# Later softmax transposes, a moved FiLM step and no copy of normalised x in a linear-attention block

## Chip, cores and metric

The kernel runs on one core of a Trainium2 chip. Its engines are TensorE (PE, with its weight loads listed as PEld), VectorE (DVE), ScalarE (ACT), GpSimd (POOL) and SyncE (SP), which issues the loads and stores. The metric is the device time of one execution in microseconds, as the median of three runs.

## What is computed

For two batches of 2048 rows of 512 numbers, with 16 heads of 32 columns (cut from the reference):

```python
xn = layernorm(x, norm_scale, norm_bias)
q, k, v = xn @ Wq + bq, xn @ Wk + bk, xn @ Wv + bv
k = where(mask, -inf, k); v = where(mask, 0, v)
q = softmax(q, over the 32 columns of a head)
k = softmax(k, over the 2048 rows)
attn = einsum('bhse,bhsd->bhed', k, v)
y = einsum('bhtd,bhed->bhte', q, attn)
scale, shift = split(silu(emb) @ film_emb_W + film_emb_b)
h = layernorm(y, film_norm_scale, film_norm_bias) * (1 + scale) + shift
out = x + silu(h) @ film_out_W + film_out_b
```

## The kernel before

The kernel is written engine by engine: each engine has its own program, and semaphores (`wait_ge`, `then_inc`) set the order between them. Within one engine, instructions run in the order written. Matrix products are kept accurate by splitting each operand into a high and a low part and adding three products (`three`, L1071 to L1075): high by high, high by low, low by high. A batch is 16 tiles of 128 rows, and the program goes through four stages for each batch.

**Projections.** SP loads tile i of x into one of two slots of `xs` (`load_p1`, L244). DVE takes mean and variance (`stats`, L688), POOL makes the reciprocal root (`rstd_x`, L347), DVE normalises in place in `xs` (`normalize`, L700, `z_at` L214). PE transposes the tile into PSUM (`transpose_z`, L1088), ACT and DVE split it into high and low part (`zT_high` L487, `zT_low` L706), and PE multiplies it by the weights of k and q (12 matmuls each). ACT also copies the normalised tile to `z32`, where it is kept for the Gram stage (`z_keep`, L493); SP reloads a slot only after this copy and the transposes. DVE adds biases and takes maxima (`k_out`, `q_add`, `q_max`), POOL subtracts the head's maximum (`q_shift`), ACT takes the exponential (`exp_q`, L497), DVE sums, POOL divides (`q_norm`), PE transposes the softmax tile (`transpose_e`, L1120) and ACT moves it out of the bank (`eT_keep`, L502). In this stage PE runs a loop, `Fori`, two tiles a pass (L1173).

**Gram stage.** For each tile PE adds exp(k) transposed times z into four banks (`gram`, L1197, 12 matmuls). ACT takes the exponential (`exp_k`) and copies the high parts (`ek_high`, `z_high`), DVE makes the low part of exp(k) and its running sum (`ek_low`, `sum_ek`), POOL the low part of z and the subtraction of k's maximum two tiles ahead. The softmax tiles 14 and 15 of q are finished inside this stage by DVE, in single steps hung on the loop over Gram tiles (`late_max`, `late_shift`, `late_sum`, `late_norm`, L922 to L942); PE transposes them ahead of Gram tiles 5 and 9 (L1244 to L1247). In the first batch the stage also computes the FiLM row: 16 units of the embedding weight, each loaded by SP, split by ACT (`film_high`) and DVE (`film_low`), and used by two matmuls of PE (`film_rows`, L1215). `film_units` (L205) says which units belong to which Gram tile.

**Attention matrix.** After the last Gram blocks PE multiplies the Gram matrix by the weights of v in four parts (`attn_part`, L1229). In the first batch it transposes the FiLM row, eight small transposes, between parts 1 and 2 (L1270 to L1275), and DVE makes scale and shift from it in five small operations (L957 to L975), ahead of the scaling of the attention matrix (L978 to L989).

**Output.** For each tile: PE's product of softmax tile and attention matrix (`attend`, L1280), DVE's statistics (`y_out`), POOL's reciprocal root, DVE's normalising (`y_norm`), PE's transposes (`transpose_y`), ACT's SiLU with the FiLM scale and shift (`silu`, L646), high and low parts, PE's output product (`project_out`), DVE's residual sum (`result`) and SP's store. PE's code here is written out tile by tile. The first three tiles of the next batch are normalised and projected at the end of this stage.

Of the kernel before, what the change touches and what calls it, by code (L numbers as in the profile page):

```python
# [34 lines left out]
def cond_block(nc, x, emb, mask, ns, nb, wq, bq, wk, bk, wv, bv, wf, bf, fs, fb, wo, bo, out):  # L35
# [13 lines left out]
    with ExitStack() as ctx:  # L49
# [79 lines left out]
        def y_bank(u):  # L129
# [19 lines left out]
        mv_ready, ve_s, rstd_ready, z_ready, z_kept, te_kept = (  # L149
            sem(n) for n in ("mv_ready", "ve_s", "rstd_ready", "z_ready", "z_kept", "te_kept"))  # L150
# [63 lines left out]
        def z_at(b, i, u):  # L214

            return z32[:, i, :] if b and isinstance(i, int) and i < 2 else xs[:, u, :]
# [5 lines left out]
        def _(sp):  # L222
# [18 lines left out]
            for b in range(B):  # L241
                n0 = b * TILES

                def load_p1(i, u):  # L244
                    sp.wait_ge(t_done, n0 + i - 1)
                    sp.wait_ge(z_kept, n0 + i - 1)
                    load_x(b, i, u)
# [27 lines left out]
                for i in range(2):  # L275
                    sp.wait_ge(t_done, n0 + TILES)
                    sp.wait_ge(z_kept, n0 + TILES)
# [173 lines left out]
        def _(act):  # L451
# [32 lines left out]
            for b in range(B):  # L484
# [22 lines left out]
                if b == 0:  # L507
                    zT_high(0, 0)
                    high_parts("k")
                    z_keep(0, 0)  # L510
                    zT_high(1, 1)
                    z_keep(1, 1)
# [3 lines left out]
                    z_keep(2, 0)  # L516
# [6 lines left out]
                    z_keep(3, 1)  # L523
                else:

                    act.wait_ge(yn_ready, n0)
                    z_keep(2, 0)
                    zT_high(2, 0)
                    exp_q(0, 0)
                    z_keep(3, 1)  # L530

                def p1_step(i, u):
# [5 lines left out]
                    z_keep(i + 2, u)  # L538

                for i in range(2, 6):  # L540
                    if b == 0 and i == 2:
                        act.wait_ge(nbsum_s, C - 1)
                        act.wait_ge(cps_done, 1)
                    if b and i == 2:
                        act.wait_ge(ts_done, n0)
                    if b and i == 4:
                        act.wait_ge(sl_ready, b * (TILES - 1))
                        act.wait_ge(o_ready, n0)
                        for slot in range(2):
                            act.wait_ge(out_st[slot], 8 * n0)  # L550
# [52 lines left out]
                for i in range(1, TILES - AHEAD):  # L603
# [32 lines left out]
                def next_zT(i):  # L636
# [3 lines left out]
                    for half, signal in enumerate((z_kept, zTh_ready)):  # L640
# [726 lines left out]
```

## Time and profile before

| | |
|---|---|
| median of 3 runs | 490.25 us (489.56 to 490.88) |
| the profiled execution | 490.64 us, span 488.6 us |
| PE busy | 459.7 us, 94% of the span, 2334 matmuls |
| PEld, DVE, ACT, POOL busy | 376.0, 338.7, 232.8, 279.7 us |
| mean granted TensorE clock | 0.989 of full speed |
| data moved | 34.74 MB, 71 GB/s on average |

The span is the time from the first to the last instruction of the profiled execution. A busy share is a mean over stages with different limits. Ends of matmuls are modelled, so two neighbours overlap in the timeline and the distance between their starts is what one costs.

### The profile page before, as it was taken

The numbers are of one execution on the slowest core, as the hardware profiler recorded it, in microseconds if no ns is written. First come the engines' busy times: TensorE is split into PE (matmuls) and PEld (weight loads), VectorE is DVE, ScalarE is ACT, GpSimd is POOL, SyncE is SP. The second block draws the span as 40 slices with busy tenths as digits, with TensorE's granted clock in tenths as the row PEclk, the third lists the DMA queues.
The fourth block names the chain that finished last, engine by engine and source line by source line (L and its number), as shares of the span: only waits on it lengthen the run. The fifth ranks groups of instructions, "written<-read, shape, count | busy, mean of one in ns | idle before, by whom it ended". The sixth has DMA issues, their size and how long they took to land. (4 is left out here: it accounts for less than half of the span.)

```text
span 488.6 us, 7652 instructions
## 1 busy us (share of the span) xinstructions
PE 459.7 (94%) x2334; PEld 376.0 (77%) x2334; DVE 338.7 (69%) x600; ACT 232.8 (48%) x455; POOL 279.7 (57%) x324
## 2 busy tenths in 40 slices
PE   4988999998999997999999999999989999899997
PEld 2766788886867786888878878888777788788885
DVE  5779988887789625655665788888788642565553
ACT  5873333332677733555543243333456643455553
POOL 2466544446599512877773444444468960487783
PEclk9998999999999998999999999999999999899999
DMA  7701011101123410334341111110100000033333
GB/s 249 270 23 44 26 39 43 43 23 37 49 64 98 143 43 1 108 130 130 129 152 65 43 44 43 43 43 21 43 1 1 2 0 0 23 130 129 130 129 109
DMA packets 19396, 34.74 MB, mean 71 GB/s; under 512 B 2572, under 2 KB 2600, under 8 KB 19368
## 3 DMA queue, kind: packets, MB, share of 16 engines
q1 hardware_dynamic: 19352, 34.38, 21.4%
q8 instruction: 15, 0.25, 0.2%
q14 instruction: 13, 0.11, 0.1%
q10 hardware_dynamic: 16, 0.00, 0.0%
HBM read 25.99 MB, written 8.39 MB: 70 GB/s over the span
## 5 line engine op out<-in xcount | busy, mean ns | idle before, releaser
L658 ACT ACTIVATE z<-PS,filmB,filmA 128x128 f32<-128x128 f32 x128 | 48.8, 457 | 62.5 <-PE PS L1079 62.5
L361 POOL TENSOR_TENSOR exp_q<-exp_q,rq 128x512 f32<-128x512 f32 x28 | 29.5, 1052 | 72.1 <-DVE rq L741 72.1
L500 ACT ACTIVATE exp_q<-eq 128x512 f32<-128x512 f32 (+1 forms) x32 | 20.2, 633 | 77.5 <-PE PS L1079 57.4
L1073 PE MATMUL PS<-Wk_high,zT_high 128*128 128x512 f32 x128 | 54.5, 426 | 0.1
L396 POOL TENSOR_TENSOR z_low<-z,z_high 128x512 fp32r<-128x512 f32 x32 | 45.3, 1422 | 15.3 <-ACT z_high L576 15.2
L1073 PE MATMUL PS<-Wo_high,ek_high 128*128 128x512 f32 x128 | 53.8, 420 | 0.2 <-DVE ek_low L1042 0.2
L1073 PE MATMUL PS<-Wq_high,zT_high 128*128 128x512 f32 x128 | 52.7, 412 | 0.0
L1075 PE MATMUL PS<-Wk_high,zT_low 128*128 128x512 f32 x128 | 51.4, 402 | 0.0
L1074 PE MATMUL PS<-Wk_low,zT_high 128*128 128x512 f32 x128 | 51.1, 399 | 0.0
L1073 PE MATMUL PS<-ek_high,z_high 128*128 128x512 f32 x128 | 51.0, 399 | 0.0
L1075 PE MATMUL PS<-Wo_high,ek_low 128*128 128x512 f32 x128 | 50.8, 397 | 0.0
L1074 PE MATMUL PS<-Wo_low,ek_high 128*128 128x512 f32 x128 | 50.5, 394 | 0.0
L1075 PE MATMUL PS<-Wq_high,zT_low 128*128 128x512 f32 x128 | 50.3, 393 | 0.0
L1074 PE MATMUL PS<-Wq_low,zT_high 128*128 128x512 f32 x128 | 50.0, 391 | 0.0
L1075 PE MATMUL PS<-ek_high,z_low 128*128 128x512 f32 x128 | 50.0, 390 | 0.0
L1074 PE MATMUL PS<-ek_low,z_high 128*128 128x512 f32 x128 | 49.9, 390 | 0.0
L1010 DVE TENSOR_TENSOR z<-PS,z 128x512 f32<-128x512 f32 x32 | 22.1, 691 | 38.6 <-PE PS L1075 38.5
L424 POOL TENSOR_TENSOR ek_low<-z,ek_high 128x512 fp32r<-128x512 f32 x28 | 36.1, 1290 | 19.3 <-ACT ek_high L672 19.3
L402 POOL TENSOR_TENSOR k<-k,k_max_rows 128x512 f32<-128x512 f32 x28 | 38.6, 1383 | 7.2 <-ACT k_max_rows L594 7.2
L432 POOL TENSOR_TENSOR z<-xs,bo_rows 128x512 f32<-128x512 f32 x32 | 41.2, 1289 | 1.8 <-DMA xs<-in_x 1.7
L356 POOL TENSOR_TENSOR eq<-eq,q_max 128x512 f32 (+1 forms) x28 | 29.7, 1060 | 20.0 <-DVE q_max L733 20.0
L1287 PE MATMUL PS<-attnT,eq 128*128 128x128 f32 x256 | 35.9, 285 | 2.2 <-DVE attnT L989 2.1
(137 smaller groups left out, 1064.2 us busy)
## 6 DMA issues: line engine op xcount, KB each, us to landing
xs<-in_x SPq DMA_DIRECT2D x62, 256.0 KB, 2.7
out<-z SPq DMA_DIRECT2D x32, 256.0 KB, 2.1
z<-in_L_cond_film_emb_W SPq DMA_DIRECT2D x16, 256.0 KB, 2.7
k<-in_L_cond_Wk SPq DMA_DIRECT2D x4, 256.0 KB, 4.8
k<-in_L_cond_Wq SPq DMA_DIRECT2D x4, 256.0 KB, 7.0
eq<-in_L_cond_Wv SPq DMA_DIRECT2D x1, 1024.0 KB, 7.8
eq<-in_L_cond_film_out_W SPq DMA_DIRECT2D x1, 1024.0 KB, 7.2
z<-in_x SPq DMA_DIRECT2D x2, 256.0 KB, 2.7
```

The source lines that it names most:

```text
L356: g.tensor_tensor(heads(eq[:, i, :]), heads(eq[:, i, :]), per_head(qm[:, u, :]), ALU.subtract).then_inc(qsub_s, 1)
L361: g.tensor_tensor(heads(es[:, :]), heads(es[:, :]), per_head(rq[:, u, :]), ALU.mult).then_inc(en_ready, 1)
L396: g.tensor_tensor(z_l[:, i % RING, :], z32[:, i, :], z_h[:, i % RING, :].bitcast(F32), ALU.subtract).then_inc(zl_ready, 1)
L402: g.tensor_tensor(k32[:, i, :], k32[:, i, :], M_sb[:, :], ALU.subtract).then_inc(ks_ready, 1)
L424: g.tensor_tensor(ek_l[:, u, :], s32[:, u, :], ek_h[:, u, :].bitcast(F32), ALU.subtract).then_inc(sl_ready, 1)
L432: g.tensor_tensor(xb[:, u, :], xs[:, u, :], bo_b[:, :], ALU.add).then_inc(xb_ready, 1)
L658: a.activation(s32[:, u, cols], PS[:, T_BANK[u], cols], ACT.Silu, bias=filmB[:, c, b:b + 1], scale=filmA[:, c, b:b + 1]).then_inc(silu_rea ...
L1010: v.tensor_tensor(ob[:, u, :], PS[:, 5 + 2 * u, :], xb[:, u, :], ALU.add).then_inc(o_ready, 1)
L1073: nc.tensor.matmul(out_ps, lh, rh, start=start, stop=False)
L1074: nc.tensor.matmul(out_ps, lh, rl, start=False, stop=False)
L1075: return nc.tensor.matmul(out_ps, ll, rh, start=False, stop=stop)
L1287: last = nc.tensor.matmul(y_bank(u)[:, j, :], eq[:, i, j * P:(j + 1) * P], R32[:, j, :], start=True, stop=True)
```

## The change

Four things are changed. First, `normalize` reads x in `xs` and writes its result to the kept place in `z32`; `z_keep` is gone from ACT, PE transposes from `z32`, and SP reloads a slot when `z_ready` says that DVE has read it. The waits that stood in front of some copies on ACT (that the places in `z32` are free of their earlier use) stand on DVE in the second batch, ahead of its loop. PE's loop of the projection stage is written out. Second, PE transposes softmax tiles 14 and 15 ahead of Gram tiles 6 and 10, ACT's moves go one tile later as well, and DVE's `late_sum` of tile 15 goes into the step of its `late_norm`. Third, the FiLM units are spread otherwise: units 0 to 7 on Gram tiles 2 to 9, the others in pairs on tiles 10 to 13. Fourth, the eight FiLM transposes stand behind the first `attend`, and DVE's five operations on them behind the first `y_out`. ACT also copies the next batch's first tiles in one piece and not in two halves.

```diff
         def film_units(i):
-            if 3 <= i <= 8:
-                return [i - 3]
-            return [6 + 2 * (i - 9), 7 + 2 * (i - 9)] if 9 <= i <= 13 else []
+            if 2 <= i <= 9:
+                return [i - 2]
+            return [8 + 2 * (i - 10), 9 + 2 * (i - 10)] if 10 <= i <= 13 else []
...
                 def load_p1(i, u):
-                    sp.wait_ge(t_done, n0 + i - 1)
-                    sp.wait_ge(z_kept, n0 + i - 1)
+                    sp.wait_ge(z_ready, n0 + i - 1)
                     load_x(b, i, u)
...
-                def z_keep(i, u):
-                    act.wait_ge(z_ready, n0 + i + 1)
-                    a.activation(z32[:, i, :], xs[:, u, :], ACT.Copy).then_inc(z_kept, 1)
...
                     if i == 2:
                         exp_q(TILES - 2, 0)
-                    if i == 6:
+                    if i == 7:
                         eT_keep(TILES - 2, 1)
                         exp_q(TILES - 1, 1)
-                    if i == 10:
+                    if i == 11:
                         eT_keep(TILES - 1, 1)
...
-                v.tensor_scalar(z_at(b, i, u), z_at(b, i, u), mv[:, slot, 0:1], rstd[:, slot:slot + 1],
+                v.tensor_scalar(z32[:, i, :], x_at(b, i, u), mv[:, slot, 0:1], rstd[:, slot:slot + 1],
                                 ALU.subtract, ALU.mult).then_inc(z_ready, 1)
...
+                if b:
+                    dve.wait_ge(ts_done, n0)
+                    dve.wait_ge(sl_ready, b * (TILES - 1))
+                    for slot in range(2):
+                        dve.wait_ge(out_st[slot], 8 * n0)
                 with dve.Fori(2 if b == 0 else 1, TILES // 2 - 1) as pair:
...
                     elif i == 5:
                         late_shift(TILES - 1, 1)
-                    elif i == 7:
+                    elif i == 8:
                         late_sum(TILES - 1, 1)
-                    elif i == 8:
                         late_norm(TILES - 1, 1)
...
-                with pe.Fori(2, TILES // 2 - 1) as pair:
-                    for u in range(2):
-                        p1_step(pair * 2 + u, u)
+                for i in range(4, TILES - 2):
+                    p1_step(i, i % 2)
...
                 for i in range(TILES - 2):
-                    if i == 5:
+                    if i == 6:
                         transpose_e(TILES - 2, 0, 7)
-                    if i == 9:
+                    if i == 10:
                         transpose_e(TILES - 1, 1, 7)
...
                 gram_block(j, 3, False, True).then_inc(g_done, 1)
-                if b == 0:
-                    for c in range(2 * C):
-                        last = nc.tensor.transpose(PS[:, 5, c * 2 * B:(c + 1) * 2 * B],
-                                                   film[:, c // C, (c % C) * P:(c % C + 1) * P],
-                                                   ident[0:2 * B, 0:2 * B])
-                    last.then_inc(filmT, 1)
                 attn_part(2)
                 attn_part(3)
...
                 attend(0, 0)
+                if b == 0:
+                    for c in range(2 * C):
+                        last = nc.tensor.transpose(PS[:, 5, c * 2 * B:(c + 1) * 2 * B],
+                                                   film[:, c // C, (c % C) * P:(c % C + 1) * P],
+                                                   ident[0:2 * B, 0:2 * B])
+                    last.then_inc(filmT, 1)
                 attend(1, 1)
```

How the change moves instructions shows at three places. A row is an instruction with what it writes and reads; in brackets is what it waits for. Line numbers of the changed kernel are its own.

PE in the first batch, from the last Gram block to the first transposes of the output stage, before (L1272 are the FiLM transposes, L1238 the attention parts, L1287 the product `attend`):

```order
L1073 MATMUL PS<-ek_high,z_high 128x512
L1074 MATMUL PS<-ek_low,z_high 128x512
L1075 MATMUL PS<-ek_high,z_low 128x512
L1272 MATMUL PS<-ident,z 128x4 x8
L1238 MATMUL PS<-z,Wv_scaled 128x128 x8
L1287 MATMUL PS<-attnT,eq 128x128 x8
L1079 MATMUL PS<-ident,z 128x128 x4
```

and now:

```order
L1051 MATMUL PS<-ek_high,z_high 128x512
L1052 MATMUL PS<-ek_low,z_high 128x512
L1053 MATMUL PS<-ek_high,z_low 128x512
L1215 MATMUL PS<-z,Wv_scaled 128x128 x8
L1258 MATMUL PS<-attnT,eq 128x128 x4
L1289 MATMUL PS<-ident,z 128x4 x8
L1258 MATMUL PS<-attnT,eq 128x128 x4
L1057 MATMUL PS<-ident,z 128x128 x4
```

The attention parts now follow the last Gram block directly, and the eight small transposes stand between the first and the second `attend`.

ACT in the first batch, Gram tiles 2 and 3, before (L500 is the exponential of softmax tile 14, L585 the high part of a FiLM unit, L576 and L572 the high parts of z and exp(k), L565 the exponential of k):

```order
L565 ACTIVATE PS<-k 128x512 [waits acc_s,ks_ready]
L500 ACTIVATE exp_q<-eq 128x512 [waits te_done,qsub_s]
L576 ACTIVATE z_high<-z 128x512 [waits g_done]
L572 ACTIVATE ek_high<-PS 128x512 [waits ek_ready,g_done]
L565 ACTIVATE PS<-k 128x512 [waits acc_s,ks_ready]
L585 ACTIVATE zT_high<-z 128x512 [waits q_done,wf_in_0]
L576 ACTIVATE z_high<-z 128x512 [waits g_done]
L572 ACTIVATE ek_high<-PS 128x512 [waits ek_ready,g_done]
```

and now:

```order
L542 ACTIVATE PS<-k 128x512 [waits acc_s,ks_ready]
L494 ACTIVATE exp_q<-eq 128x512 [waits te_done,qsub_s]
L562 ACTIVATE zT_high<-z 128x512 [waits q_done,wf_in_0]
L553 ACTIVATE z_high<-z 128x512 [waits g_done]
L549 ACTIVATE ek_high<-PS 128x512 [waits ek_ready,g_done]
L542 ACTIVATE PS<-k 128x512 [waits acc_s,ks_ready]
L562 ACTIVATE zT_high<-z 128x512 [waits q_done,wf_in_1]
L553 ACTIVATE z_high<-z 128x512 [waits g_done]
```

Unit 0 has moved from tile 3 to tile 2, right behind the exponential of tile 14, and unit 1 to tile 3; each is ahead of the high parts of its tile.

DVE in the first batch, Gram tiles 7 and 8, before (L891 is the low part of a FiLM unit, L879 and L887 the low part and the sum of exp(k), L737, L741 and L919 the sum, its reciprocal and the normalising of softmax tile 15):

```order
L891 TENSOR_TENSOR zT_low<-z,zT_high 128x512 [waits wf_high]
L879 TENSOR_TENSOR ek_low<-PS,ek_high 128x512 [waits g_done,ekh_s]
L887 TENSOR_TENSOR colbuf<-PS,colbuf 128x512 [waits acc_s]
L737 TENSOR_REDUCE q_sum<-exp_q 128x16 [waits eq_ready]
L741 RECIPROCAL rq<-q_sum 128x16 [waits qsum_s]
L891 TENSOR_TENSOR zT_low<-z,zT_high 128x512 [waits wf_high]
L879 TENSOR_TENSOR ek_low<-PS,ek_high 128x512 [waits g_done,ekh_s]
L887 TENSOR_TENSOR colbuf<-PS,colbuf 128x512 [waits acc_s]
L919 TENSOR_TENSOR exp_q<-exp_q,rq 128x512 [waits rq_s]
```

and now:

```order
L871 TENSOR_TENSOR zT_low<-z,zT_high 128x512 [waits wf_high]
L859 TENSOR_TENSOR ek_low<-PS,ek_high 128x512 [waits g_done,ekh_s]
L867 TENSOR_TENSOR colbuf<-PS,colbuf 128x512 [waits acc_s]
L871 TENSOR_TENSOR zT_low<-z,zT_high 128x512 [waits wf_high]
L859 TENSOR_TENSOR ek_low<-PS,ek_high 128x512 [waits g_done,ekh_s]
L867 TENSOR_TENSOR colbuf<-PS,colbuf 128x512 [waits acc_s]
L711 TENSOR_REDUCE q_sum<-exp_q 128x16 [waits eq_ready]
L715 RECIPROCAL rq<-q_sum 128x16 [waits qsum_s]
L899 TENSOR_TENSOR exp_q<-exp_q,rq 128x512 [waits rq_s]
```

The sum of tile 15 and its reciprocal have left tile 7 and stand in tile 8 directly ahead of the normalising.

## Rows read from the trace of the kernel before

**Rows 1.** Page, parts 1 and 2: busy times, and granted clock in 40 slices.

```profile
PE 459.7 (94%) x2334; PEld 376.0 (77%) x2334; DVE 338.7 (69%) x600; ACT 232.8 (48%) x455; POOL 279.7 (57%) x324
...
PEclk9998999999999998999999999999999999899999
```

**Rows 2.** Windows: loop, output start, output stage; columns as its head row says.

```profile
core 0: us, PE busy (x) PEld busy (x) DVE busy (x) ACT busy (x) POOL busy (x), PEclk, DMA share, GB/s
80.00:100.00 20.00, 20.00 (x101) 16.47 (x100) 16.69 (x33) 6.71 (x12) 8.99 (x13) 1.00 0.16 48
190.60:194.00 3.40, 3.40 (x15) 3.05 (x15) 2.37 (x6) 2.57 (x8) 0.74 (x2) 0.52 0.00 0
220.00:240.00 20.00, 20.00 (x119) 17.30 (x118) 10.98 (x20) 10.28 (x25) 15.84 (x21) 1.00 0.40 132
```

**Rows 3.** PE's waits: waited for, us in total, times, longest.

```profile
PE PS L1079 <- DVE exp_q L919: 3.2, 3, 1.2
```

**Rows 4.** Timeline, second batch, Gram stage: start, length, what, idle before.

```profile
376.24 0.66 PE L1079 MATMUL PS<-ident,exp_q 128*128 128x128 f32 x4 [1.14 <-DVE exp_q L919]
...
384.76 0.68 DVE L737 TENSOR_REDUCE q_sum<-exp_q 128x16 f32<-128x512 f32 x1
...
387.48 1.44 DVE L919 TENSOR_TENSOR exp_q<-exp_q,rq 128x512 f32<-128x512 f32 x1
...
388.97 0.66 PE L1079 MATMUL PS<-ident,exp_q 128*128 128x128 f32 x4 [1.17 <-DVE exp_q L919]
```

**Rows 5.** Timeline, first batch, Gram tiles 2 to 6.

```profile
132.45 0.63 ACT L500 ACTIVATE exp_q<-eq 128x512 f32<-128x512 f32 x1 [2.23 <-DVE eq L910]
...
133.85 0.39 PE L1073 MATMUL PS<-ek_high,z_high 128*128 128x512 f32 x1
...
135.92 0.87 DVE L891 TENSOR_TENSOR zT_low<-z,zT_high 128x512 fp32r<-128x512 f32 x1
...
141.47 1.76 DVE L891 TENSOR_TENSOR zT_low<-z,zT_high 128x512 fp32r<-128x512 f32 x1
...
141.60 0.66 PE L1079 MATMUL PS<-ident,exp_q 128*128 128x128 f32 x4 [0.91 <-DVE exp_q L919]
...
146.25 0.69 DVE L891 TENSOR_TENSOR zT_low<-z,zT_high 128x512 fp32r<-128x512 f32 x1 [1.22 <-ACT zT_high L585]
```

**Rows 6.** Timeline, first batch, FiLM step and start of the output stage.

```profile
182.44 0.65 PE L1272 MATMUL PS<-ident,z 4*128 4x4 f32 x8
...
183.02 2.05 PE L1238 MATMUL PS<-z,Wv_scaled 128*128 128x128 f32 x16
...
183.13 0.17 DVE L962 TENSOR_TENSOR film_cols<-PS,vec_c 128x16 f32<-128x16 f32 x1 [1.48 <-PE PS L1272]
...
183.82 0.17 DVE L974 TENSOR_TENSOR filmB<-filmB,film_cols 128x8 f32<-128x8 f32 x1
...
184.07 1.28 ACT L658 ACT_TABLE_LOAD   x1 [0.92 <-DVE filmB L974]
...
188.37 0.18 DVE L996 BATCH_NORM_AGGREGATE mean_var<-bn_parts 128x2 f32<-128x6 f32 x1
...
189.55 0.81 DVE L1001 TENSOR_SCALAR z<-PS,mean_var,rstd 128x512 f32<-128x512 f32 x1 [1.00 <-POOL rstd L418]
...
190.42 0.85 PE L1079 MATMUL PS<-ident,z 128*128 128x128 f32 x4 [1.97 <-DVE z L1001]
...
191.30 0.46 ACT L658 ACTIVATE z<-PS,filmB,filmA 128x128 f32<-128x128 f32 x1 [5.95 <-PE PS L1079]
```

**Rows 7.** Groups by line, then timeline of the first batch, projection tiles 3 and 4.

```profile
L495 ACT ACTIVATE z<-xs 128x512 f32 (+1 forms) x30 | 18.7, 625 | 5.2 <-DVE xs L703 5.1
...
41.61 0.58 ACT L505 ACTIVATE eq<-PS 128x512 f32<-128x512 f32 x1
...
42.96 0.63 ACT L495 ACTIVATE z<-xs 128x512 f32<-128x512 f32 x1 [0.77 <-DVE xs L703]
...
43.50 2.17 ACT L475 ACTIVATE Wo_high<-eq 128x512 fp32r<-128x512 f32 x4
...
48.30 0.65 PE L1079 MATMUL PS<-ident,exp_q 128*128 128x128 f32 x4 [0.33 <-POOL exp_q L361]
```

More of the change, by code:

```diff
@@ L148, in cond_block @@
             sem(n) for n in ("mneg_s", "emb_ready", "film_row", "filmT", "film_ready"))
-        mv_ready, ve_s, rstd_ready, z_ready, z_kept, te_kept = (
-            sem(n) for n in ("mv_ready", "ve_s", "rstd_ready", "z_ready", "z_kept", "te_kept"))
+        mv_ready, ve_s, rstd_ready, z_ready, te_kept = (
+            sem(n) for n in ("mv_ready", "ve_s", "rstd_ready", "z_ready", "te_kept"))
         t_done, zTh_ready, zTl_ready = sem("t_done"), sem("zTh_ready"), sem("zTl_ready")
@@ L275, in _ @@
                 for i in range(2):
-                    sp.wait_ge(t_done, n0 + TILES)
-                    sp.wait_ge(z_kept, n0 + TILES)
+                    sp.wait_ge(z_ready, n0 + TILES)
                     load_x(b, i, i)
@@ L537, in p1_step @@
                     eT_keep(i - 2, u)
-                    z_keep(i + 2, u)
                 for i in range(2, 6):
[L541 to L550, printed above, removed]
                     p1_step(i, i % 2)
@@ L638, in next_zT @@
                     act.wait_ge(t_done, n0 + TILES + i + 1)
-                    for half, signal in enumerate((z_kept, zTh_ready)):
-                        cols = slice(half * C // 2, (half + 1) * C // 2)
-                        a.activation(zT_h[:, i, cols, :],
-                                     PS[:, 4 + i, half * D // 2:(half + 1) * D // 2].rearrange("p (c t) -> p c t", t=P),
-                                     ACT.Copy).then_inc(signal, 1)
+                    a.activation(zT_h[:, i, :, :], PS[:, 4 + i, :].rearrange("p (c t) -> p c t", c=C),
+                                 ACT.Copy).then_inc(zTh_ready, 1)
                 def silu(i, u):
@@ L695, in stats @@
                     x_arrived(dve, b, i, u, False)
-                v.bn_stats(bst[:, slot, :], z_at(b, i, u))
+                v.bn_stats(bst[:, slot, :], x_at(b, i, u))
                 dve.drain()
@@ L1021, in _ @@
                 y_out(0, 0)
+                if b == 0:
+                    dve.wait_ge(filmT, 1)
+                    fT = PS[:, 5, 0:2 * C * 2 * B].rearrange("p (c k b) -> p c k b", k=2, b=B)
+                    v.tensor_tensor(filmT_s[:, :, :], fT[:, :, 0, :],
+                                    bf_c.unsqueeze(2).broadcast_to([P, 2 * C, B]), ALU.add).then_inc(film_out, 1)
+                    dve.wait_ge(film_out, 1)
+                    v.tensor_tensor(filmT_s[:, :, :], filmT_s[:, :, :], fT[:, :, 1, :], ALU.add).then_inc(film_out, 1)
+                    dve.wait_ge(film_out, 2)
+                    v.scalar_tensor_tensor(out=filmA[:, :, :], in0=filmT_s[:, 0:C, :], scalar=1.0,
+                                           in1=fs_c.unsqueeze(2).broadcast_to([P, C, B]), op0=ALU.add,
+                                           op1=ALU.mult).then_inc(film_ready, 1)
+                    v.scalar_tensor_tensor(out=filmB[:, :, :], in0=filmT_s[:, 0:C, :], scalar=1.0,
+                                           in1=fb_c.unsqueeze(2).broadcast_to([P, C, B]), op0=ALU.add,
+                                           op1=ALU.mult).then_inc(film_out, 1)
+                    dve.wait_ge(film_out, 3)
+                    v.tensor_tensor(filmB[:, :, :], filmB[:, :, :], filmT_s[:, C:2 * C, :],
+                                    ALU.add).then_inc(film_ready, 1)
                 y_norm(0, 0)
@@ L1090, in transpose_z @@
                 need(pe, zTl_ready, b * TILES + i - 1)
-                transposes(4 + u, z_at(b, i, u)).then_inc(t_done, 1)
+                transposes(4 + u, z32[:, i, :]).then_inc(t_done, 1)
             pe.wait_ge(ident_s, 2)
@@ L1315, in _ @@
                 attend(0, 0)
+                if b == 0:
+                    for c in range(2 * C):
[3 more added lines that the diff above has]
+                    last.then_inc(filmT, 1)
                 attend(1, 1)
```

25 lines of the change are left out of this document (1 added, 24 removed).

## Prediction

> **What bounds the kernel now.** I read the page's busy shares first: TensorE (PE) works 94% of the span and no other engine more than 69% [rows 1]. So a change pays only where PE stands still or runs at its lower clock. The second row of that group is the granted clock in forty slices: it is full almost everywhere, with single dips. The windows come next: in the projection loop (80 to 100 us) and in the output stage (220 to 240 us) PE is busy for 20.00 of 20.00 us [rows 2]. There, a copy removed from ScalarE (ACT) or a transfer that starts earlier buys nothing. What is left is a list of single PE waits, and the list of waits names one group that the change aims at: 3.2 us in three waits for the vector engine's (DVE) normalised softmax tile, line L919 [rows 3]. The timeline then gives the place of each.
>
> **Part 1, second batch, the two softmax tiles moved behind one more Gram tile.** PE waited 1.14 us at 376.24 for tile 14 and 1.17 us at 388.97 for tile 15 [rows 4]. Between them (from 376.24 to 388.97 - 1.17 = 387.80) lie one set of transposes and four Gram tiles, 11.56 us, so about 2.8 us a Gram tile with 0.4 us for the transposes. Tile 14: PE now does one more Gram tile before it asks, 2.8 us against 1.14 us, and its operands are two tiles ahead. The wait goes whole: -1.1. Tile 15: everything is 1.14 us earlier; PE would begin Gram tile 9 at 387.80 - 1.14 = 386.66 and ask at 389.4. DVE now has the sum (0.68 us at 384.76 in the row, plus a short reciprocal, together 0.9 us) in the same step as the normalising, so that one starts at 387.48 - 1.14 + 0.9 = 387.24 and ends 1.44 us later at 388.7, 0.7 us in time. -1.2. What could be late next is DVE's low part of Gram tile 11, right behind it on DVE; PE wants that only a Gram tile after the transposes, 2.8 us later. Together **-2.3**; bounds: -2.3 if all goes, -1.1 if the second wait stays whole.
>
> **Part 2, first batch, the same move and FiLM weight units one tile earlier.** The wait of 0.91 us at 141.60 goes in the same way [rows 5]. But unit 0 now stands behind Gram tile 2 and not 3. Its chain: ACT's exponential of tile 14 starts at 132.45 and takes 0.63; the unit's high part follows (ACT copies of this size take the same), to about 133.6; DVE's low part then takes 0.69 where POOL leaves it alone (146.25), so 134.3. PE is free at 133.85, where Gram tile 3 began before: a new wait of 0.5 us. Units 1 to 3 must now be split by DVE one tile sooner too, into the stretch where it also has the maximum, sum and normalising of the late softmax tiles. Per tile DVE has some 0.7 + 0.7 us for the low part and the column sum, 0.7 to 0.9 for a late step, and 0.9 for the unit (135.92): 3.2 us. PE takes 2.8 + 0.5 with one unit. They run level, and I put 0.2 us of waiting on each of the three units. Waits removed: 0.91; added: 0.5 + 0.6. Sum **+0.2**. Bounds: only the first new wait, 0.5 - 0.91 = -0.4; or each of three units as long as the slowest one in the trace, 1.76 us at 141.47 with POOL subtracting beside it, 0.85 us more each: 0.5 + 2.6 - 0.9 = +2.2. I stay near the lower end, since the low part at 135.92, nearest in place, took 0.87.
> The Trainium skill's page "GPSIMD Engine Reference", section 1 (Specifications), says that GpSimd shares its SBUF interfaces with VectorE and contends with DVE instructions that have two SBUF inputs, which speaks against putting these units where POOL is busiest. The trace has both cases, 0.69 and 1.76; if the rule held for all three units, the sum would be that of the upper bound.
> Units 8 and 9 stay at Gram tile 10, but tile 15 is now transposed just ahead of it, and unit 8 waits until ACT has moved that tile out of the bank. ACT gets there after five copies of 0.5 to 0.6 us counted from the end of Gram tile 9, 3.4 us; PE has a unit, the transposes and a Gram tile to do, 3.7 us. Cost nothing, cover 0.3 us.
>
> **Part 3, FiLM transposes behind the first output product.** They hold PE from 182.44 to 183.02 in front of the last two attention parts [rows 6], on the chain attention parts, DVE scaling, first product. Taken out: **-0.6**. In their new place PE stood idle anyway, waiting 1.97 us until 190.42. DVE's five small FiLM operations (183.13 to 183.99, 0.86 us) now follow the first product's statistics (end 188.55) and fit into the 1.00 us for which DVE waits there for POOL's reciprocal root, until 189.55. ACT's table load, which waits for the last of them, moves from 184.07 to about 189.4 - 0.6 and lasts 1.28, to 190.1; the first SiLU wants it at 191.30 - 0.6 = 190.7. Cover 0.6 us; if DVE were later than that, the excess would go on the path. Bounds: -0.6 and 0.
>
> **Part 4, normalised x straight to its kept place.** Thirty ACT copies go, 18.7 us of ACT time [rows 7], and the normalising writes the same 512 columns elsewhere. Nearly all of it lies beside a PE that is busy throughout [rows 2]: nothing. At the start of batch 1 PE waits for ACT through POOL once: the output weight's high parts at 43.50 stand right behind a copy at 42.96 that had itself waited for DVE. Without it they follow ACT's move at 41.61, so start about 1.3 us sooner, POOL is free sooner, and PE's 0.33 us wait at 48.30 goes: **-0.3**. The same shift moves POOL's subtractions onto other DVE operations, so the bounds are -1.2 and +0.6. The loads of x now wait for one semaphore; they never were what DVE waited for past the first tile. DVE's new waits in batch 2 are for the last store of batch 1; in the loop's place they are met long before. Unrolling PE's loop: 0, as PE has no idle time in the loop.
>
> **Sum**: -2.3 + 0.2 - 0.6 - 0.3 = -3.0 us. The profiled execution took 490.64 us (span 488.6 and 2.0 around it), 0.39 over the median of 490.25. Against the median that gives 487.2 us.
>
> **Rivals.**
> A, the clock stays up. After the 1.97 us wait at 190.42 PE ran from 190.60 to 194.00 at 0.52 of full clock, so mostly at its lower level of 1.2 GHz and not at 2.4 GHz [rows 2, 6]; after the waits of 1.14 and 1.17 us the page shows no dip [rows 1, 4]. In the changed kernel the FiLM transposes cut that idle piece to 1.3 us, near the waits that cost no clock. If it stays up, the first output chunk and the transposes ahead of it, about 1.7 us at the lower clock, take half: -0.9 more, 486.3 us. Against it: the trace has no wait of PE between 1.2 and 1.97 us, so no row tells where the clock begins to fall.
> The skill's page "TensorE: Matmul & The Clock Gate", Part 1, says that the gate's window of activity runs free of the program, so that the place of a switch moves; by that rule this could go either way from a shift of 0.6 us alone.
> B, the waits only change owner. Units 1 to 3 take DVE as long as its slowest one, and PE waits for them where it waited for the softmax tile: part 2 at +2.2 in place of +0.2, 489.2 us. For it: DVE and POOL are both busy in this stretch and one unit did take 1.76 us. Against: the second batch has no FiLM units, and its 2.3 us stay.
> C, slower: the unrolled loop. PE's projection code is now straight-line, ten steps a batch in place of five passes of a loop. If fetching it held PE by more than 3.0/20 = 0.15 us a step, the whole gain would be gone; at 0.25 us a step the time is 492.2 us. Against: the output stage's PE code is straight-line already and shows 20.00 of 20.00 us busy [rows 2].
> D, the change does less than it says: tile 15's wait stays, as its chain ends 0.7 us before PE asks; a single contended DVE operation more would use that. +1.2 at most, 488.4 us.
>
> **How the numbers follow.** Forecast 0.55; A 0.13; B 0.15; C 0.06; D 0.11. A measurement of this kernel can tell about 0.3% (1.5 us) from no change, so faster means below 488.8. The forecast, A and D (with few of their edges above it) and the lighter part of B make faster 0.79; the heavier part of B and the edges make the same 0.14; C and what I don't see make slower 0.07. The range: down by the lower bounds of parts 2 and 4 and A together, -0.6 - 0.9 - 0.9 = -2.4 from the forecast at most, of which I take 1.9: 485.3; up to B: 489.3.
>
> **What would show it.** In the changed profile: the waits on L919's tile gone or below 0.3 us in batch 2; a new wait of about 0.5 us in front of the first FiLM unit, after Gram tile 2; the two last attention parts following the last Gram block without a break; the table load ending before the first SiLU; the copies gone from ACT and the projection loop's PE steps as long as before. The prediction is wrong if PE waits for L891's successor by more than 1.5 us in sum, if the PE steps of the projection grow, or if the table load sits on the path.

## The result, and the profile after

The changed kernel takes 485.44 us (484.29 to 487.2, 4 runs) against 490.56 us (489.56 to 492.14, 4 runs) of the kernel before, measured beside it: a ratio of 0.9891, interval 0.9869 to 0.9913. On the 490.25 us of the table above that is 484.9 us, faster by about 1.1%. The direction was forecast, the size was not: 487.2, with 485.3 as the lower end.

The page of the changed kernel, its span, PE's row and the granted clock [rows 1]:

```profile
span 482.7 us, 7534 instructions
...
PE 456.5 (95%) x2334; PEld 373.7 (77%) x2334; DVE 339.5 (70%) x600; ACT 216.3 (45%) x423; POOL 279.9 (58%) x324
...
PEclk9998999999999999999999999999999999999999
```

PE has the same 2334 matmuls in a span shorter by 5.9 us. The clock row has one 8 behind the start, in the fourth slice; before there were three, in slices 4, 16 and 35. So this one execution exaggerates: part of the 5.9 us is the clock, and the medians differ by 5.1 us. The experiments take the two apart. Parts 1 to 4 below are numbered as in the prediction.

The list of waits no longer has the normalised softmax tile (it was 3.2 us [rows 3]); grown in it, from 0.2 us, is DVE's low part in the output product, most of it in the last tile:

```profile
PE PS L1051 <- DVE ek_low L1020: 1.0, 2, 0.8
```

Timeline of PE in the second batch's Gram stage, around softmax tile 14 and at tile 15 (start, length, what; nothing in brackets means no idle time before it) [rows 4]:

```profile
374.17 0.39 PE L1053 MATMUL PS<-ek_high,z_low 128*128 128x512 f32 x1
374.40 0.60 PE L1057 MATMUL PS<-ident,exp_q 128*128 128x128 f32 x4
374.76 0.48 PE L1051 MATMUL PS<-ek_high,z_high 128*128 128x512 f32 x1
...
385.76 0.60 PE L1057 MATMUL PS<-ident,exp_q 128*128 128x128 f32 x4
```

Both sets of transposes follow a Gram matmul 0.23 us behind its start, like any other matmul. The first batch has two waits in front of FiLM units, and DVE's late step behind which the second one stands [rows 5]:

```profile
132.99 0.39 PE L1200 MATMUL PS<-zT_high,emb_high_low 128*4 128x512 f32 x1 [0.37 <-DVE zT_low L871]
...
153.06 1.78 DVE L899 TENSOR_TENSOR exp_q<-exp_q,rq 128x512 f32<-128x512 f32 x1
154.77 1.77 DVE L871 TENSOR_TENSOR zT_low<-z,zT_high 128x512 fp32r<-128x512 f32 x1
...
156.59 0.40 PE L1200 MATMUL PS<-zT_high,emb_high_low 128*4 128x512 f32 x1 [0.48 <-DVE zT_low L871]
```

The first is unit 0, as forecast (0.37 us for 0.5). The second is unit 7 at Gram tile 9: its low part on DVE stands behind the late sum and the normalising of softmax tile 15, and both took 1.8 us where DVE needs 0.7 undisturbed.

Around the FiLM transposes of the first batch, PE and ACT [rows 6]:

```profile
185.21 0.65 PE L1289 MATMUL PS<-ident,z 4*128 4x4 f32 x8
...
187.09 1.28 ACT L632 ACT_TABLE_LOAD   x1 [5.51 <-DVE filmB L997]
...
188.13 0.66 PE L1057 MATMUL PS<-ident,z 128*128 128x128 f32 x4 [1.19 <-DVE z L960]
...
188.83 0.46 ACT L632 ACTIVATE z<-PS,filmB,filmA 128x128 f32<-128x128 f32 x1 [0.45 <-PE PS L1057]
```

The table load ends at 188.37, 0.46 us ahead of the first SiLU, which waits for PE: it was off the path with a cover of 0.46 us where 0.6 was forecast.

At the end of the span there is a wait that was not there before, 0.81 us; POOL's last residual sum and DVE's last low part run side by side:

```profile
474.61 1.29 POOL L430 TENSOR_TENSOR z<-xs,bo_rows 128x512 f32<-128x512 f32 x1 [2.58 <-DMA xs<-in_x]
...
474.71 1.74 DVE L1020 TENSOR_TENSOR ek_low<-z,ek_high 128x512 fp32r<-128x512 f32 x1 [1.52 <-ACT ek_high L646]
...
476.50 0.50 PE L1051 MATMUL PS<-Wo_high,ek_high 128*128 128x512 f32 x1 [0.81 <-DVE ek_low L1020]
```

### The profile page after: what moved, and what is told of

It is laid out like the page before. It is cut to its first block and busy times, and to the rows that moved or that the text cites. A ratio compares the mean times of both kernels' runs of the same rounds, so it can differ in the third digit from the quotient of the medians.

```text
span 482.7 us, 7534 instructions
## 1 busy us (share of the span) xinstructions
PE 456.5 (95%) x2334; PEld 373.7 (77%) x2334; DVE 339.5 (70%) x600; ACT 216.3 (45%) x423; POOL 279.9 (58%) x324
## 5 line engine op out<-in xcount | busy, mean ns | idle before, releaser
L1057 PE MATMUL PS<-ident,z 128*128 128x128 f32 x256 | 39.5, 278 | 10.1 <-DVE z L677 4.8
L1057 PEld LDWEIGHTS PS<-ident,z 128*128 128x128 f32 x256 | 31.4, 142 | 19.8 <-DVE z L677 6.9
L488 ACT ACTIVATE zT_high<-PS 128x512 fp32r<-128x512 f32 x30 | 17.9, 597 | 57.6 <-PE PS L1057 57.6
```

What stands on the lines that cost most here:

```text
L488: a.activation(zT_h[:, u, :, :], PS[:, 4 + u, :].rearrange("p (c t) -> p c t", c=C), ACT.Copy).then_inc(zTh_ready, 1)
L1057: last = nc.tensor.transpose(PS[:, bank, c * P:(c + 1) * P], src[:, c * P:(c + 1) * P], ident[:, :])
```

## Experiments

All were measured in five rounds, each beside the kernel before on the same chip (one chip for e1 to e4, others for e5 to e8, e9 to e12 and e13 to e16); a ratio is to that kernel. "Filled" kernels are meant to hold PE's clock up with products that nobody reads.

**The two kernels again (e1, e2).** No edit. Theory 1 of their expectations: whether the clock falls behind a wait of 2 us changes from execution to execution. Theory 2: the program sets it.

> The kernel before, unchanged, timed again. In the profile before, PE fell to about half its clock three times behind a wait of 2 us (at 44, 191 and 419 us, mean clock 0.989); in the changed one it never did (0.996), although two of the three waits are as long. Theory 1 (whether the clock falls behind a 2 us wait is a matter of the moment of the run, not of the program): some runs of this kernel show a mean clock near 0.996 and are about 2.5 us shorter, and its runs spread over some 3 us. Theory 2 (the clock falls in this program and not in the changed one): every run has a clock near 0.989 and 489.5 to 491 us.

> The changed kernel, timed again. Theory 1: some runs have a clock near 0.986 to 0.99 and lie near 487, others 0.996 and near 484.5, in shares like those of the kernel before; run by run at equal clock it is 3 to 3.5 us below the kernel before. Theory 2: nearly all runs have 0.996 and about 484.5.

Before: 490.83 us, ratio 1.0006 (0.9991 to 1.0022). After: 485.51 us, 0.9905 (0.9882 to 0.9927). The mean granted clock of the kernel before was 0.988 to 0.993 in each of 37 executions; of the changed kernel's ten (with the four above) it was 0.986 in one, 0.988 in one, 0.992 in two, 0.996 in five, 0.999 in one, and time mostly went with it: 487.2 us at 0.986, 486.3 at 0.988, 484.3 to 484.8 for four of the five at 0.996. In the kernel before it did not: the nine executions at 0.992 took 489.1 to 489.5 us, the fourteen at 0.993 took 490.9 to 491.7, and what parts these two groups is not shown. So the fall of the clock does vary within one program (theory 1), though the program shifts how often (theory 2). Neither settles how much of the gain it is. One statement of the first expectation is wrong: in the changed kernel's profile the clock fell too, to 0.50 between 44 and 46 us; that is the 8 in the fourth slice.

**Parts 1 and 2 alone, part 3 alone, part 4 alone (e3, e4, e5).** The kernel before with the hunks of the diff named; e3:

```diff
-            if 3 <= i <= 8:
-                return [i - 3]
-            return [6 + 2 * (i - 9), 7 + 2 * (i - 9)] if 9 <= i <= 13 else []
+            if 2 <= i <= 9:
+                return [i - 2]
+            return [8 + 2 * (i - 10), 9 + 2 * (i - 10)] if 10 <= i <= 13 else []
...
-                    if i == 5:
+                    if i == 6:
                         transpose_e(TILES - 2, 0, 7)
...
```

e4 moves only the `if b == 0:` blocks with `filmT` behind `attend(0, 0)` on PE and `y_out(0, 0)` on DVE; e5 has only `normalize` into `z32`, without `z_keep` and with PE's loop written out.

> The kernel before with parts 1 and 2 of the change alone: the two softmax tiles one Gram tile later, the FiLM units and ACT's moves with them. By the steps of the prediction: 2.3 us less in the second batch, 0.2 more in the first, so -2.1. By the timeline of the changed kernel: 2.7 less in the second and 0.3 less in the first batch, so -3.0 at equal clock. Theory 2 for the clock leaves it where the kernel before has it, if this part is not what moved it.

> The kernel before with the FiLM transposes and their five DVE operations behind the first output product, alone. -0.6 at equal clock by the prediction. If filling the 2 us wait of the first output stage is what keeps the clock up there (rival A), the dip near 191 us is gone in all runs and it is -1.5; the dips near 44 and 419 us stay.

> Only part 4 of the change: normalised x written straight to its kept place, no copies on ScalarE, PE's projection loop written out. The forecast's theory: -0.3 us (490.2 against 490.5), by PE's 0.33 us wait at 48.30 alone. Rival, from the trace of the changed kernel, where PE reaches the transposes of 52.55 us already at 51.19: the subtraction on POOL and DVE's normalising behind it also come earlier, the waits of 0.33 and 0.84 us shrink together, -1.2 us (489.3), and the rest of the batch keeps it. If the gain beyond the forecast were the clock alone, this kernel is within 0.5 us of the one before.

e3: 487.89 us, 0.9947 (0.9927 to 0.9968). e4: 488.57 us, 0.9975 (0.9956 to 0.9993). e5: 490.01 us, 0.9985 (0.9967 to 1.0004). By the ratios the three gains are 2.6, 1.2 and 0.7 us and add up to 4.6, but each interval is a microsecond wide on either side; e5 can't tell -0.3 from -1.2 and is inconclusive. In e4 the clock did not simply stay up where the FiLM transposes now stand: its twelve executions had 0.985 to 0.999, and in the profiled one it was 0.58 from 187 to 190 us.

**The clock held up (e6, e7).** Matmuls of 128x512 into a bank that the next transposes overwrite, in front of the three waits of PE of about 2 us (six each; three at the one that the FiLM transposes already shorten; the edit of e6):

```diff
+            def fill(bank, n):
+                for _ in range(n):
+                    nc.tensor.matmul(PS[:, bank, :], Wh["k"][:, 0, 0:P], Wh["k"][:, 0, :], start=True, stop=True)
...
+                fill(T_BANK[0], 3 if b == 0 else 6)
                 transpose_y(0, 0)
```

> The changed kernel with idle PE filled by products that nobody reads: six 128x512 matmuls (0.23 us apart, 1.4 us) ahead of the normalising wait at 42.75 us, three ahead of the wait for the first transposes of the first output stage, six in the second. Theory that the clock falls behind the 2 us waits in some executions and costs time: granted clock 0.996 or more in every run, no fallen slice behind these three places, times near the shortest of the changed kernel (484.3 to 484.7) and closer together. Theory that the fall of the clock has nothing to do with these waits, or is hidden by the waits behind it: same time as the changed kernel (485.5) with the same spread, or slower by up to 1 us by the filling itself.

> The kernel before with the same filling, six matmuls at each of the three waits. With the clock held in both, what is left between this kernel and the filled changed kernel is the change in waits alone. Theory that the extra gain is mostly in the waits: the difference stays 4 us or more (this kernel 488.8 to 489.5). Theory that the extra gain (2 us over the forecast) is the clock: the difference falls to the forecast's 3.0 us, and this kernel comes to 487.5 or below.

After, filled: 484.02 us, 0.9877 (0.9857 to 0.9896), clock 0.999 or 1.0 in every execution. Before, filled: 489.36 us, 0.9971 (0.9957 to 0.9984), 0.997 or 1.0. By the ratios filling gave 1.4 us to the kernel before and 0.7 to 1.4 to the changed one, and between the two filled kernels lie 4.6 us (5.3 by their medians), against 4.7 to 5.3 unfilled. By these ratios the clock has 0.1 to 0.7 us of the difference, but each ratio's interval is about a microsecond on either side.

The traces are finer. In the kernel before, PE's transposes at 42.98 and 52.55 us are 9.57 us apart although the clock was at 0.50 between 44 and 46; with the clock held up they are 9.57 us apart as well, since PE waits for DVE at the second (43.42 and 52.99). There the fall costs nothing. From the first output product to the second Gram stage the unfilled profiles took 171.46 us (before) and 170.47 (changed), the filled ones 170.61 and 170.49: there the fall cost the kernel before 0.85 us. From the second batch's first output product to the engines' last instruction it was 71.35 and 71.41 against 70.57 and 70.43: the kernel before lost 0.8 us by the clock, and the changed one about as much with its new wait at the end (0.81 us). **So most of the gain beyond the forecast is not the clock.** It is in the waits, and two filled traces, free of fallen clock, show where.

The filled kernel before, rows of PE at the stage borders:

```profile
32.16 0.66 PE L1079 MATMUL PS<-ident,exp_q 128*128 128x128 f32 x4 [0.77 <-POOL exp_q L361]
...
52.99 0.66 PE L1079 MATMUL PS<-ident,xs 128*128 128x128 f32 x4 [0.86 <-DVE xs L703]
...
119.67 0.66 PE L1079 MATMUL PS<-ident,colbuf 128*128 128x128 f32 x4 [1.04 <-DVE colbuf L724]
...
122.34 0.66 PE L1079 MATMUL PS<-ident,colbuf 128*128 128x128 f32 x4 [0.61 <-DVE colbuf L866]
...
186.55 2.20 PE L1292 MATMUL PS<-attnT,eq 128*128 128x128 f32 x15 [1.07 <-DVE attnT L989]
...
357.16 0.65 PE L1079 MATMUL PS<-ident,colbuf 128*128 128x128 f32 x4 [0.62 <-DVE colbuf L866]
...
414.40 2.31 PE L1292 MATMUL PS<-attnT,eq 128*128 128x128 f32 x16 [1.07 <-DVE attnT L989]
```

and the filled changed kernel:

```profile
31.65 0.65 PE L1057 MATMUL PS<-ident,exp_q 128*128 128x128 f32 x4 [0.77 <-POOL exp_q L359]
...
51.43 0.66 PE L1057 MATMUL PS<-ident,z 128*128 128x128 f32 x4 [1.05 <-DVE z L677]
...
118.14 0.66 PE L1057 MATMUL PS<-ident,colbuf 128*128 128x128 f32 x4 [1.07 <-DVE colbuf L698]
...
120.80 0.66 PE L1057 MATMUL PS<-ident,colbuf 128*128 128x128 f32 x4 [0.62 <-DVE colbuf L846]
...
184.11 1.42 PE L1263 MATMUL PS<-attnT,eq 128*128 128x128 f32 x8 [1.07 <-DVE attnT L948]
...
354.60 0.65 PE L1057 MATMUL PS<-ident,colbuf 128*128 128x128 f32 x4 [0.62 <-DVE colbuf L846]
...
409.09 2.31 PE L1263 MATMUL PS<-attnT,eq 128*128 128x128 f32 x16 [1.07 <-DVE attnT L948]
```

From the first row to the second 20.83 us became 19.78; the projection loop (second to third) stayed, 66.68 and 66.71; the first Gram stage with the attention matrix (fourth to fifth) went from 64.21 to 63.31; the second one from 57.24 to 54.49. The first rows themselves, 0.51 us apart, are no part of the gain: in the profiles of either kernel and its variants they lie anywhere from 31.1 to 32.3 us.

**Each part alone, filled (e9, e10, e11).** The fills of e7 in e5, e3 and e4 (three in place of six behind the moved FiLM transposes).

> Part 4 alone, with the idle PE filled as in the filled kernel before (489.4 us), so that the clock stays up. Theory that part 4 is where the forecast was too small: the transposes of the sixth tile's normalised x come 1.0 to 1.3 us sooner than in the filled kernel before (there at 52.99 us, the one ahead of it 9.57 us earlier at 43.42), nothing behind it changes, time 488.1 to 488.4. Rival, the forecast's -0.3 us: 489.1.

> Parts 1 and 2 alone, filled. Theory that a wait costs PE more than the trace prints as idle, since the modelled end of the matmul ahead of it lies some 0.16 us behind the start of the next one when nothing waits: second batch's Gram stage -2.7 us and first batch's -0.3 us, together -3.0 (486.4 against the filled 489.4). Rival, the forecast's terms as printed: -2.3 + 0.2 = -2.1 (487.3).

> Part 3 alone, filled, with three filling matmuls and not six ahead of the first output stage's transposes, where the FiLM transposes now stand. Forecast: -0.6 us (488.8 against the filled 489.4) with the clock held. Rival, that the -1.2 us measured for this part without filling was more than the clock: 488.2.

e9: 488.07 us, 0.9946 (0.9928 to 0.9963). e10: 486.17 us, 0.991 (0.9891 to 0.9929). e11: 489.29 us, 0.997 (0.9956 to 0.9985). Rows of PE, part 4 alone:

```profile
31.51 0.66 PE L1059 MATMUL PS<-ident,exp_q 128*128 128x128 f32 x4 [0.76 <-POOL exp_q L359]
...
51.30 0.66 PE L1059 MATMUL PS<-ident,z 128*128 128x128 f32 x4 [1.07 <-DVE z L677]
```

parts 1 and 2 alone:

```profile
122.49 0.66 PE L1078 MATMUL PS<-ident,colbuf 128*128 128x128 f32 x4 [0.63 <-DVE colbuf L866]
...
186.49 2.20 PE L1291 MATMUL PS<-attnT,eq 128*128 128x128 f32 x15 [1.07 <-DVE attnT L988]
...
357.02 0.66 PE L1078 MATMUL PS<-ident,colbuf 128*128 128x128 f32 x4 [0.62 <-DVE colbuf L866]
...
411.51 2.31 PE L1291 MATMUL PS<-attnT,eq 128*128 128x128 f32 x16 [1.07 <-DVE attnT L988]
```

part 3 alone:

```profile
122.36 0.66 PE L1077 MATMUL PS<-ident,colbuf 128*128 128x128 f32 x4 [0.62 <-DVE colbuf L866]
...
185.85 1.41 PE L1284 MATMUL PS<-attnT,eq 128*128 128x128 f32 x8 [1.07 <-DVE attnT L968]
...
481.10 0.50 PE L1071 MATMUL PS<-Wo_high,ek_high 128*128 128x512 f32 x1 [0.70 <-DVE ek_low L1040]
```

| stretch of PE | filled before | the part alone | all four | measured | forecast |
|---|---|---|---|---|---|
| softmax transposes at 32 us to sixth tile's z | 20.83 | 19.79 (part 4) | 19.78 | -1.04 | -0.3 |
| first Gram stage, FiLM units | 64.21 | 64.00 (part 2) | | -0.21 | +0.2 |
| the same stretch, FiLM transposes | 64.21 | 63.49 (part 3) | 63.31 | -0.72 | -0.6 |
| second Gram stage | 57.24 | 54.49 (part 1) | 54.49 | -2.75 | -2.3 |

The four add up to -4.7 us. Part 3's run was not faster than e7 (489.29 against 489.36) although its trace is 0.7 us ahead up to the last tile: there the wait of 0.70 us gives it back, as the 0.81 us do in the changed kernel. In seven of its twelve executions the clock was also at 0.997 or less, so its median carries both. By its median e11 missed the forecast of -0.6; e9 and e10 came within 0.2 us of their theories and not near the forecast.

**Units where they were (e8).** The changed kernel with `film_units` as before.

> The changed kernel with the FiLM units spread as before (units 0 to 5 on Gram tiles 3 to 8, then pairs from tile 9). Theory that moving them one tile earlier costs what the trace shows (waits of 0.37 us for unit 0 and 0.48 us for unit 8): 0.4 to 0.9 us faster than the changed kernel, 484.6 to 485.1. Rival: pairs on tile 9, ahead of the transposes of softmax tile 15 and beside DVE's late steps, make PE wait there instead: same or slower, 485.5 to 486.5.

485.78 us (483.81 to 487.83), 0.9913 (0.9884 to 0.9941): not to be told from the changed kernel. Its trace has no wait for unit 0, but 0.68 us at Gram tile 9 in place of 0.48, so the earlier spread neither costs nor gives by what can be told here. (The wait of 0.48 us that the expectation gives to unit 8 is unit 7's.)

**DVE's order at tile 9 (e12).** On the filled changed kernel:

```diff
                         late_sum(TILES - 1, 1)
+                        for n in film_units(9) if b == 0 else ():
+                            film_low(n)
                         late_norm(TILES - 1, 1)
```

with unit 7 left out of its old place.

> The filled changed kernel, and on DVE the low part of FiLM unit 7 moved between the two late steps of softmax tile 15, where it stood behind both. Theory that PE's wait of 0.48 us at Gram tile 9 is for that order on DVE: the wait goes, the transposes of tile 15 behind it come just in time, 483.5 us against 484.0. Rival: the two operations run 1.8 us each whichever comes first, and the wait moves from unit 7 to the transposes of tile 15: 484.0.

484.36 us (483.18 to 484.84), 0.9873 (0.9854 to 0.9892). The wait is gone from the trace (from 120.22, the row that answers to 120.80 in e6, to the first output product at 183.12 PE takes 62.90 us against 63.31), but the medians of e6 and e12 don't tell it: the expected 483.5 us did not come.

**The end put in order (e13 to e16).** POOL's last residual sum waits for DVE's last low part:

```diff
+                        if i == TILES - 1:
+                            pool.wait_ge(sl_ready, (b + 1) * (TILES - 1))
                         residual(i, i % 2)
```

e13 is this on e7, e14 on e11, e15 on e6, e16 on e12; in e14 to e16 the moved FiLM transposes have four fills behind them.

> The filled kernel before, and POOL's last residual sum made to wait for DVE's last low part, so that the two no longer run side by side. Theory that DVE's subtraction makes no headway while POOL's sum runs: the last low part takes 0.69 us in every run, the time is 489.0 to 489.4 and its spread is less than the filled kernel's 1.8 us. Rival: the spread comes from the start of the kernel alone and stays.

> Part 3 alone on top of the same, with four filling matmuls behind the moved FiLM transposes. Theory that the 0.7 us of the trace are real and only the end hid them: 0.6 to 0.7 us below the steady kernel before. Rival: the gain is taken back in another wait, same time within 0.2 us.

> The filled changed kernel with the same order at the end. Theory that the four parts are worth -1.1 (part 4), -0.3 (part 2), -0.7 (part 3), -2.7 (part 1) and add up: 4.8 us below the steady kernel before, 484.3. Rival, the forecast's terms: 3.0 us below it, 486.2.

> The same with DVE's low part of FiLM unit 7 between the two late steps of softmax tile 15. In the trace of the run without the new end the wait of 0.48 us at Gram tile 9 was gone and no other had come: 0.4 to 0.6 us below the steady changed kernel, 483.8. Rival: the order matters only in some runs, same time within 0.2 us.

e13: 488.84 us (488.53 to 489.04), 0.997 (0.9961 to 0.9978). e14: 488.54 us (487.68 to 489.71), 0.9967 (0.9951 to 0.9983). e15: 484.73 us (484.35 to 484.95), 0.9887 (0.987 to 0.9904). e16: 484.47 us (483.75 to 484.86), 0.9882 (0.9864 to 0.99). In the profiled runs of all four the last low part takes 0.69 us, and no wait is left in the last tile. The twelve executions of e13 lie within 0.5 us, those of e7 within 1.8. That speaks for the end as the source of most of e7's spread, as expected. The medians show no gain for the changed kernel (e15 and e16 against e6 and e12). e13 and e15 differ by 4.1 us. That is more than the forecast's 3.0 and less than the 4.8 expected; e15's trace shows a reason. At the start of batch 1 it gained 0.60 us in place of 1.04 (31.44 to 52.34 in e13, 32.12 to 52.42 in e15: 20.90 and 20.30 us), as POOL, now earlier, met another DVE operation there and DVE had to wait:

```profile
43.21 2.54 POOL L333 TENSOR_TENSOR Wo_low<-eq,Wo_high 128x512 fp32r<-128x512 f32 x2 [1.68 <-ACT Wo_high L475]
...
44.52 1.78 DVE L700 TENSOR_TENSOR colbuf<-colbuf,k 128x512 f32<-128x512 f32 x1
```

In e9 the same sum on DVE took 0.68 us, and the POOL pair 3.15 in place of 2.54. Of the nine profiles with part 4, six have 19.76 to 19.79 us for this stretch and three (e5, e15, e16) 20.30 or 20.31; of the nine without it, eight have 20.83 to 20.90. So part 4 is worth about 1.1 us or 0.55 there, and what decides between them is not shown. Part 3 in e14 is not resolved by its median: four of its eight executions had a clock of 0.996; the two at 1.0 took 487.68 and 487.75 us, 0.8 us under the fastest of e13. Its profiled execution keeps part 3's 0.72 us (63.49 for 64.21) and loses 0.55 at the start of batch 1 (21.45 for 20.90): behind a wait of 1.91 us at 47.74 that no fill covers, PE ran at a clock of 0.50 from 50 to 52 us.

All filled versions of the change beat both kernels by their medians: e6 484.02, e12 484.36, e16 484.47, e15 484.73 us against 485.4 to 485.5 of the change alone. The intervals of the ratios overlap, so the step from the change to e16 (about 1 us) is likely and not shown; e16 has no end wait and no wait for unit 7, but is only 0.26 us below e15, less than the 0.4 to 0.6 expected.

## Why the prediction was off

**The frame held.** PE bounds the kernel, and only single waits were worth anything: the loop is 66.7 us in all filled traces, with 30 copies fewer on ACT and PE's loop written out. Rival C (slower by fetching the unrolled loop) is refuted by that row, D by the two transposes without a wait, B by units 1 to 3, which show none at all.

**Part 4, the step that failed most.** I followed the copy that goes to PE's next wait only (0.33 us at 48.30, "-0.3"), and put what lies behind it into the bounds, -1.2 to +0.6. It is -1.04. The 0.33 us was also the wrong size: PE had just run at half its clock (0.50 between 44 and 46 us) and came late to that wait; with the clock held up it is 1.90 us, and 0.59 with part 4. The chain, in the filled kernel before, ACT, POOL, DVE and that wait of PE:

```profile
43.94 2.18 ACT L475 ACTIVATE Wo_high<-eq 128x512 fp32r<-128x512 f32 x4
...
48.57 1.06 POOL L356 TENSOR_TENSOR eq<-eq,q_max 128x512 f32<-128x512 f32 x1
...
48.64 1.03 DVE L853 CAST emb_high_low<-emb_zero 128x16 fp32r<-128x16 f32 x1
48.74 0.65 PE L1079 MATMUL PS<-ident,exp_q 128*128 128x128 f32 x4 [1.90 <-POOL exp_q L361]
...
49.58 0.68 DVE L696 BATCH_NORM_STATS2 bn_parts<-xs 128x6 f32<-128x512 f32 x1
...
51.45 1.49 DVE L703 TENSOR_SCALAR xs<-xs,mean_var,rstd 128x512 f32<-128x512 f32 x1 [0.36 <-POOL rstd L351]
```

and with part 4 alone:

```profile
41.91 2.18 ACT L473 ACTIVATE Wo_high<-eq 128x512 fp32r<-128x512 f32 x4
...
46.72 1.05 POOL L354 TENSOR_TENSOR eq<-eq,q_max 128x512 f32<-128x512 f32 x1
46.82 0.66 PE L1059 MATMUL PS<-ident,exp_q 128*128 128x128 f32 x4 [0.59 <-POOL exp_q L359]
...
47.80 0.17 DVE L827 CAST emb_high_low<-emb_zero 128x16 fp32r<-128x16 f32 x1
47.88 0.69 DVE L670 BATCH_NORM_STATS2 bn_parts<-xs 128x6 f32<-128x512 f32 x1
...
49.88 1.36 DVE L677 TENSOR_SCALAR z<-xs,mean_var,rstd 128x512 f32 x1 [0.48 <-POOL rstd L349]
```

The output weight's copies start 2.03 us sooner (1.41 beyond the 0.62 us by which PE is ahead there anyway, 42.80 against 43.42). POOL is through its subtraction of the head's maximum sooner, and so DVE's last small embedding copy no longer runs beside it: 0.17 us and not 1.03. The statistics and the normalising of the sixth tile follow, 1.57 us sooner at 49.88 (0.95 beyond the 0.62), and that is what PE waits for at 52.99 (51.30 with part 4). This second wait ends last, so it sets the -1.04; the first alone shrank by 1.31. The step to take was to follow the moved work past the next PE wait to the one after it, through what runs beside what.

**Part 1, mis-sized by 0.45 us.** "-2.3 if all goes" was called a bound, and it is not one. Timeline of the kernel before, the matmuls on both sides of the wait at 376.24 [rows 4]:

```profile
374.72 0.39 PE L1075 MATMUL PS<-ek_high,z_low 128*128 128x512 f32 x1
...
376.65 0.47 PE L1073 MATMUL PS<-ek_high,z_high 128*128 128x512 f32 x1
```

From 374.72 to 376.65 PE spent 1.93 us; in the changed kernel the same three steps take 0.59 (374.17 to 374.76). The wait was worth 1.34 us, and the trace printed 1.14. The rest is the tail of the matmul ahead (its row says 0.39 us, and the next starts after 0.23 when nothing is waited for) and a slower first step behind. The Trainium skill's page "TensorE: Matmul & The Clock Gate", section "Step-by-step: what each phase is for", states a reason: the drain of one matmul lies under the filling of the next, and a wait uncovers it. The 0.16 us between the row's length and the next start agree with that, but a matmul's end is modelled in the profile, so they don't show it. Tile 15 gives the same: 387.42 to 389.38 before, 1.96 us, and 385.53 to 386.11 now, 0.58, so 1.38 us for a printed 1.17. The two waits make 0.4 of the 0.45 us.

**Part 2, -0.21 where +0.2 stood.** The first wait came (0.37 us); the three of 0.2 us did not; unit 8 went through as forecast, but unit 7, ahead of it, waits 0.48 us, which I did not look at. The same 0.2 us hidden behind the printed 0.91 us helped: from the start of the matmul ahead to the start of the one behind it was 1.72 us (140.29 to 142.01), and 0.58 in e10, so the wait was worth 1.14.

**Part 3** was right: -0.7 for -0.6, with the table load covered. From the last Gram matmul to the next attention part the filled kernel before takes 0.91 us, part 3 alone 0.23. What it gains can be lost in the last tile.

**Rival A** got its stretch: in the changed kernel's profile the clock stays up behind 188.13, and the 0.85 us that the fall cost the kernel before there is the forecast's -0.9. But it is not the program's doing alone, as e4 shows, and in that execution the wait of 0.81 us at the end took as much back. e6 and e7 show that the clock does not carry the difference of the two kernels; holding it up is worth about a microsecond to both.

So the range was too narrow below for two reasons, both of the sum: a price taken as the printed idle time, and a chain followed for one link. There was a third: its own lower bounds added up to -2.4, 484.8 us, and it took 1.9 of them without a reason. That the full 2.4 would just have held the measured 484.9 is in part luck, as it counts rival A and not what part 1 lacked.

## What to carry to other kernels

A wait that goes is worth its printed idle time and the refill around it: measure it from the start of the matmul ahead to the start of the one behind, against the same distance where nothing waits. When work on a helper engine moves, look at which operations of DVE and POOL it moves beside one another, up to the second wait of the bounding engine. A wait printed where the clock had fallen is not its size at full clock. Where single executions scatter by as much as the change is worth, hold the clock up with idle products in both versions and compare traces stage by stage, more than one trace of each.

## What the runs showed of the hardware

While POOL works on SBUF operands, DVE makes next to no headway in some of its instructions, and ends a fixed time behind POOL. A DVE copy of 128x16 that takes 0.17 us ended at 49.67 beside a POOL subtraction that ended at 49.63; in the last tile of the changed kernel POOL ended at 475.90 and DVE's 128x512 subtraction, 0.69 us alone, at 476.45, so 0.04 and 0.55 us behind. The Trainium skill's page "SBUF — State Buffer", section "SBUF: two separate sides", states a lock held for a whole instruction, the other engine blocked; these rows agree. The prediction's unit of 1.76 us is the same case: it ended at 143.23 us, 0.55 us behind the POOL subtraction that ran from 140.86 to 142.68.

The moment at which a load lands decided over 0.7 us in the last tile: POOL waited 1.57 us for it in e6, 2.46 in e11 and 2.58 in the changed kernel, and PE then waited 0, 0.70 and 0.81 us. With POOL ordered behind DVE (e13 to e16) PE did not wait there at all.
